# First-layer attention output transposed by VectorE through PSUM instead of by TensorE, and a beginning ordered by batches

## The edit

In the first layer all 16 batches now go through `turn_and_normalise` on VectorE, and its intermediate tile lies in the upper half of the output's PSUM bank instead of in SBUF. `o_turn`, `o_out`, `o_back` and `a_out` are left for batches 16 to 28 and 30. The value bias is no longer added by ScalarE; it is projected once and summed into the residual's bias. The first layer's output projection goes to the upper half of the O bank, so the next values wait for its reader. The beginning is taken batch by batch: K and Q of group 0 are made in halves, the norm of group 0 is applied by VectorE, K and Q of groups 1 to 3 are projected ahead of the turns of their step, TensorE's filler transposes go from 54 to 30, and the loads are reordered. All engines get separate orders for even and odd steps. The core of the diff:

```diff
+        LAST, LAST_G = N - 1, NG - 1
+        TURNED = [*range(NB), LAST - 2, LAST]
+        by_dve = lambda n: n in TURNED
+        by_pe = lambda n: any_batch(n) and not by_dve(n)
+        turned_by_dve = lambda n: sum(k <= n for k in TURNED)
+        turned_by_pe = lambda n: n + 1 - turned_by_dve(n)
...
                     pe.wait_ge(s_max, UN * LAST + n - LAST + 2)
                 if b == 0:
                     pe.wait_ge(s_vaug, G + 1)
-                if 0 < n < LAST - 1:
-                    pe.wait_ge(s_aT, n)
+                if by_dve(n - 1):
+                    pe.wait_ge(s_on, n)
+                elif 0 < n < LAST - 1:
+                    pe.wait_ge(s_aT, turned_by_pe(n - 1))
+                if n == 0:
+                    pe.wait_ge(s_bsum, 2)
+                if 2 <= n <= NB:
+                    pe.wait_ge(s_x2, (n - 2) // 2 + 1)
                 for xx in halves:
...
             def turn_xn(G):
                 pe.wait_ge(s_xn, G + 1)
-                if G >= 3:
-                    pe.wait_ge(s_x2, G - 2)
+                if G == 1:
+                    pe.wait_ge(s_k0_dve, 2)
...
+                mm(D_ps[0][:, 0:TG], wk, src_k, start=True, stop=True)
+                mm(D_ps[0][:, TG:2 * TG], wq, src_q, start=True, stop=True).then_inc(s_QK, 1)
+            def k_first(b, bank_act, bank_dve):
+                for bank in (bank_act, bank_dve):
+                    mm(bank, W(W_K), tT[:, half(b)], start=True, stop=True).then_inc(s_K0, 1)
+            def q_first(b):
+                if b == 1:
+                    pe.wait_ge(s_q0, 1)
+                mm(E_ps[:, half(b)], W(W_Q), tT[:, half(b)], start=True, stop=True).then_inc(s_Q0, 1)
             def v_project(m):
                 G = m + 1
                 if G == 0:
-                    pe.wait_ge(s_k0_act, 2)
-                    pe.wait_ge(s_k0_dve, 2)
+                    pe.wait_ge(s_k0_act, 4)
                     pe.wait_ge(s_w_v, 16)
...
                     else:
                         pe.wait_ge(s_max, UN * N - 1)
-                elif first_layer(G - 1):
+                elif G == NG0:
                     pe.wait_ge(s_hTa, G)
-                elif G > NG0:
-                    pe.wait_ge(s_y, G - NG0)
                 elif G == 0:
-                    pe.wait_ge(s_tT, 3)
-                    pe.wait_ge(s_w_0, 16)
+                    pe.wait_ge(s_w_go, 16)
                     pe.wait_ge(s_c[0], 16)
                 if G == NG0 // 2:
                     pe.wait_ge(s_c[1], 16)
-                if G < NG - 2:
-                    pe.wait_ge(s_aT, 2 * G + 2)
-                else:
-                    pe.wait_ge(s_aT, 2 * G + 1)
+                if first_layer(G):
+                    pe.wait_ge(s_aTt, 2 * G + 2)
+                else:
+                    pe.wait_ge(s_aT, turned_by_pe(2 * G + (G < NG - 2)))
                 for b in range(1 if G == NG - 2 else 2):
                     if first_layer(G):
                         mm(bank[:, half(b)], cT[:, (2 * G + b) * S:(2 * G + b + 1) * S], W(W_G), start=True, stop=False)
...
+                pe.wait_ge(s_w_go, 16)
                 pe.wait_ge(s_bv, 1)
-                mm(out, ident[:], x3b_all[:, g, half(b)], start=True, stop=False)
-                mm(out, bv_wide[:], W(W_O1), start=False, stop=False)
-            def attn_out_turned(n, out, done):
-                pe.wait_ge(s_aTt, 1 if n < LAST else 2)
-                mm(out, aT[:, n // 2 % 2, n % 2], W(W_O1T), start=False, stop=True).then_inc(done, 1)
...
                 for _ in range(count):
                     transpose(O_ps[:, half(0)], ident[:], ident[:])
-            pe.wait_ge(s_ident, 2)
-            keep_busy(28)
+            def start():
+                pe.wait_ge(s_ident, 2)
+                keep_busy(19)
+                turn_xn(0)
+                keep_busy(5)
+                pe.wait_ge(s_w_kq, 16)
+                pe.wait_ge(s_tT, 1)
+                k_first(0, D_ps[0][:, half(0)], D_ps[1][:, half(0)])
+                q_first(0)
+                pe.wait_ge(s_k0_act, 2)
+                k_first(1, D_ps[0][:, half(1)], O_ps[:, half(3)])
+                scores(0)
+                q_first(1)
             def early_step(n):
                 m, odd = divmod(n, 2)
-                if any_batch(n):
+                if n > 0:
                     scores(n)
-                if any_batch(n - 1):
                     turn(n - 1, 2)
-                if n == 0:
-                    v_project(-1)
                 if odd:
-                    if n > 0:
-                        v_project(m)
-                else:
+                    v_project(m)
+                    if first_layer(m - 1):
+                        attn_out(m - 1)
+                else:
+                    if n == 0:
+                        v_project(-1)
                     if first_layer(m + 1):
                         turn_xn(m + 1)
-                    if n == -2:
-                        keep_busy(5)
                     if n == 0:
-                        keep_busy(14)
+                        pe.wait_ge(s_k0_dve, 4)
+                        keep_busy(6)
+                        project_bv()
                     if first_layer(m - 3):
                         ff(m - 3, 0)
-                if any_batch(n - 2):
+                if by_pe(n - 2):
                     o_turn(n - 2)
-                if any_batch(n - 1):
+                if n > 0:
                     turn(n - 1, 3)
                 if odd and first_layer(m - 2):
                     hidden_a(m - 2)
                 elif not odd and first_layer(m - 3):
                     ff(m - 3, 1)
-                if any_batch(n - 2):
+                if by_pe(n - 2):
                     o_back(n - 2)
-                if any_batch(n):
-                    turn(n, 0)
-                    turn(n, 1)
+                if not odd and m < 3:
+                    qk(m + 1)
+                turn(n, 0)
+                turn(n, 1)
                 if odd:
                     if first_layer(m - 2):
                         hidden_b(m - 2)
-                    if any_group(m - 1):
+                    if m - 1 == NG0:
                         attn_out(m - 1)
                 else:
-                    if any_group(m + 1):
+                    if m >= 3:
                         qk(m + 1)
-                    if n == -2:
-                        keep_busy(7)
                     if any_group(m - 2):
                         turn_xn2(m - 2)
-                if any_batch(n - 1) and n + 1 < LATE:
+                if n > 0 and n + 1 < LATE:
...
                 act.wait_ge(s_oback, turned_by_pe(n))
-                if G >= 2:
-                    act.wait_ge(s_OP, G - 1)
-                A(aT[:, G % 2, b], out_bank(n)[:, half(0)], ACT.Identity, bias=col(BV if first_layer(G) else BV1)).then_inc(s_aT, 1)
+                act.wait_ge(s_OP, G - 1)
+                A(aT[:, G % 2, b], out_bank(n)[:, half(0)], ACT.Identity, bias=col(BV1)).then_inc(s_aT, 1)
             def norm_a(g):
...
             def turn_and_normalise(n):
                 G, b = divmod(n, 2)
-                k = 1 if n < LAST else 2
+                k = turned_by_dve(n)
+                o_t = out_bank(n)[:, TG:2 * TG]
                 dve.wait_ge(s_V, n + 1)
-                V.transpose(o_t[:].rearrange("p (q x e) -> p q x e", q=4, x=2),
+                V.transpose(o_t.rearrange("p (q x e) -> p q x e", q=4, x=2),
                             out_bank(n)[:, 0:NT * VW].rearrange("p (x q e) -> p q x e", x=2, q=4)).then_inc(s_ot, 1)
                 dve.wait_ge(s_ot, k)
-                ov = o_t[:].rearrange("p (t w) -> p t w", w=VW)[:, :, 0:2 * OW].rearrange("p t (y e) -> p t y e", e=OW)
+                ov = o_t.rearrange("p (t w) -> p t w", w=VW)[:, :, 0:2 * OW].rearrange("p t (y e) -> p t y e", e=OW)
                 rv = rden[:].rearrange("p (t y) -> p t y", y=2)
                 V.reciprocal(rv, ov[:, :, :, HD]).then_inc(s_rden, 1)
                 dve.wait_ge(s_rden, n + 1)
-                dve.wait_ge(s_oback, turned_by_pe(n - 1))
+                if n > NB:
+                    dve.wait_ge(s_oback, turned_by_pe(n - 1))
                 o_flat = o_n[:].rearrange("p h d -> p (h d)")
                 V.tensor_tensor(o_flat.rearrange("p (t y d) -> p t y d", y=2, d=HD), ov[:, :, :, 0:HD],
                                 rv.unsqueeze(3).to_broadcast([128, NT, 2, HD]), ALU.mult).then_inc(s_on, 1)
                 dve.wait_ge(s_on, n + 1)
-                dve.wait_ge(s_OP, G - 1)
+                if G >= 2:
+                    dve.wait_ge(s_OP, G - 1)
                 V.transpose(aT[:, G % 2, b], o_flat).then_inc(s_aTt, 1)
             def normalise(n):
                 dve.wait_ge(s_oturn, turned_by_pe(n))
-                if n == LAST - 1:
...
                     dve.wait_ge(s_x3b, g - 1)
                 V.tensor_tensor(x3[:, g % 2], D_ps[0][:, 0:TG], x2b[:, g % 2], ALU.add).then_inc(s_x3, 1)
-            def k0_out():
```

(218 more changed lines are left out.)

112 lines of the change are left out of this document (52 added, 60 removed).

## The program it belongs to

```python
# layer 0 (mask per batch)
tgt1 = layer_norm(tgt, g1, be1)
q, k, v = tgt1 @ Wq.T + bq, tgt1 @ Wk.T + bk, tgt1 @ Wv.T + bv      # 16 heads of 8
score = q @ k.T / sqrt(8) + (1 - mask) * -1e9
tgt = tgt + (softmax(score) @ v) @ Wo.T + bo
tgt = tgt + memory @ Wg.T + bg
tgt = tgt + relu(layer_norm(tgt, g2, be2) @ W1.T + b1) @ W2.T + b2
# layer 1 (query = result of layer 0, key_value = memory, no mask)
Q, K, V = query @ Wq1.T + bq1, memory @ Wk1.T + bk1, memory @ Wv1.T + bv1
output = (softmax(Q @ K.T / sqrt(8)) @ V) @ W_o.T + b_o
x = output + query
return (x - mu) / sqrt(var + 1e-5) * ln_gamma + ln_beta
```

## Where the time went without the edit

| what | before |
|---|---|
| time, median of 3 | 236.69 us |
| the profiled execution | 236.62 us |
| its span in the profile | 234.8 us |
| mean granted TensorE clock | 0.99 |
| PE busy | 222.5 us (95%) |
| PEld (weight loads) busy | 173.9 us (74%) |
| POOL busy | 180.6 us (77%) |
| DVE busy | 162.1 us (69%) |
| ACT busy | 152.6 us (65%) |
| chain that ended last | PE 88%, DVE 5%, ACT 2% |

### One profiled run, no edit

One profiled execution on the slowest core, in us unless ns is written; L12 is line 12 of the kernel. 1 busy time (PEld: TensorE's weight loads), 2 busy tenths in 40 slices (PEclk: granted clock), 3 DMA queues, 4 the chain that ended last, 5 costly groups with the idle time before them and its releaser, 6 DMA issues.

```text
span 234.8 us, 7494 instructions
## 1 busy us (share of the span) xinstructions
PE 222.5 (95%) x2434; PEld 173.9 (74%) x2434; DVE 162.1 (69%) x1262; ACT 152.6 (65%) x345; POOL 180.6 (77%) x232
## 2 busy tenths in 40 slices
PE   7978888999999999999999999999999999999992
PEld 7665665779887797878877798777677777777770
DVE  3276777667776686556755578567778888789882
ACT  2466656678767877677665775667666658584752
POOL 2879988968888888778876687576877978788941
PEclk9999999999999999999999999999999999999996
DMA  6502910000000000000000000000000100000002
GB/s 177 216 0 70 333 39 3 27 0 4 22 3 22 4 3 24 1 20 8 0 24 3 10 15 4 25 3 13 15 22 4 45 3 28 22 25 24 25 3 89
DMA packets 7670, 8.10 MB, mean 34 GB/s; under 512 B 1616, under 2 KB 6992, under 8 KB 7632
## 3 DMA queue, kind: packets, MB, share of 16 engines
q1 hardware_dynamic: 7344, 7.35, 9.5%
q10 hardware_dynamic: 288, 0.27, 0.4%
HBM read 4.60 MB, written 1.05 MB: 24 GB/s over the span
## 4 chain that ended last, share of the span: by engine, by line
PE 88%; DVE 5%; ACT 2%; issue 1%; DMA 1%; POOL 0%; POOLq 0%; ACTq 0%
PE E L279 17%; PE S L243 14%; PE O L260 13%; PE D L405 6%; PE D L279 4%; PE S L279 4%; PE D L357 3%; PE D L388 3%; PE D L397 3%; PE D L358 3%; PE O L285 3%; PE O L290 2%; DVE t_sb L779 2%; PE D L441 2%; PE D L440 2%; PE D L375 1%
## 5 line engine op out<-in xcount | busy, mean ns | idle before, releaser
L997 POOL TENSOR_TENSOR t_sb<-t_sb,mx 128x512 f32<-128x512 f32 x128 | 130.9, 1040 | 29.8 <-DVE t_sb L781 15.7
L594 ACT ACTIVATE p_sb<-E 128x512 f32<-128x512 f32 x85 | 50.7, 597 | 41.7 <-PE E L279 40.4
L779 DVE CUSTOM_DVE_ANT_0 t_sb<-S,mb 128x128 f32<-128x128 f32 x256 | 57.1, 285 | 25.4 <-PE S L243 25.4
L781 DVE TENSOR_SCALAR_CACHE_REDUCE t_sb<-S 128x128 f32<-128x128 f32 x256 | 56.1, 286 | 16.9 <-PE S L243 16.9
L279 PE MATMUL E<-ident,t_sb 128*128 128x128 f32 x340 | 52.7, 278 | 2.1 <-ACT p_sb L594 1.8
L279 PEld LDWEIGHTS E<-ident,t_sb 128*128 128x128 f32 x340 | 37.4, 141 | 21.1 <-issue 14.8
L243 PE MATMUL S<-kbd,q_sb 32*128 32x512 f32 x256 | 36.5, 639 | 0.0
L260 PE MATMUL O<-p_sb,v_aug 128*32 128x128 f32 x960 | 32.4, 276 | 0.0
L260 PEld LDWEIGHTS O<-p_sb,v_aug 128*32 128x32 f32 x960 | 24.4, 109 | 4.8 <-issue 3.3
L781 DVE DVE_READ_ACCUMULATOR t_sb<-S 128x1 f32 x256 | 21.2, 83 | 0.0
L779 DVE DVE_READ_ACCUMULATOR2_ANT mx<- 128x1 f32 x256 | 21.2, 83 | 0.0
(11 more groups left out here) (151 smaller groups left out, 373.5 us busy)
## 6 DMA issues: line engine op xcount, KB each, us to landing
kbd<-k_sb SPq DMA_DIRECT2D x60, 32.0 KB, 1.8
x_all<-in_x SPq DMA_DIRECT2D x8, 128.0 KB, 4.2
m_all<-in_mask SPq DMA_DIRECT2D x8, 128.0 KB, 4.3
cT<-in_ctxT SPq DMA_DIRECT2D x2, 512.0 KB, 6.3
out_dram<-y_out SPq DMA_DIRECT2D x7, 128.0 KB, 2.0
wT<-in_w SPq DMA_DIRECT2D x1, 640.0 KB, 7.0
wT<-in_w SPq DMA_DIRECT2D x1, 320.0 KB, 3.4
rep<-in_rows ACTq DMA_DIRECT2D x1, 256.0 KB, 4.4
```

The costliest lines, as they stand in the source:

```text
L594: A(p_sb[:, u % RP], turn_bank(n, r)[:], ACT.Exp).then_inc(s_exp, 1)
L779: last = V.tensor_tensor_reduce(t, s, mb[:, n % 2], 1.0, -3.4e38, ALU.add, ALU.max, top)
L781: last = V.tensor_scalar(t, s, 1.0, None, ALU.mult, ALU.max, accum_out=top)
L997: G_.tensor_tensor(t, t, mx[:, u % RT].unsqueeze(2).to_broadcast([128, UH, S]), ALU.subtract).then_inc(s_sub, 1)
```

## Measured

Run time went down by 2.3%.

The changed kernel takes 231.37 us against 236.65 us before (medians of 4 runs each); the ratio is 0.9772, 95% interval 0.9753 to 0.9791. It is faster by 5.3 us, less than the 8 us forecast, and inside the range. One of the four executions of the changed kernel took 234.71 us at a lower granted clock (0.98 against 0.99 to 1.00) and is left out of the ratio.

A forecast was written before the change was run, and what follows sets the result against it. TensorE was taken to bound the stretch where the change acts; 236.7 us less 8 for the transposes, plus 1.5 for waits, less 1.5 for the beginning gives 228.7 us, range 223.5 to 233.5.

The forecast's parts named there:

- TensorE bounds the first layer: Where the change acts, TensorE is the limit, busy 30.00 of 30 us from 60 to 90 us.
- The prediction's least step for GpSimd: First layer: GpSimd, busy 25.35 of 30 us, allows a step of 6.5 us at best.
- 0.5 us a batch for the transposes, 8 us in all: First layer: three transposes a batch leaving TensorE save 0.5 us in each of 16 batches, 8 us.
- The 1.5 us of waiting for VectorE that the prediction counted in: TensorE's waits for VectorE's result over thirteen batches, 20 to 120 us, counted into 0.78 us a batch.
- 1.5 us given back for waits behind VectorE: First layer: the scores' maxima wait behind the turning in VectorE's in-order queue, costing 1.5 us.
- The prediction's way to a slower kernel: VectorE's longer chain costs 0.6 us more than TensorE saves in each of 16 batches: about 239 us; slower 0.09.
- 0.8 to 1.1 us more on VectorE: First layer, per batch: VectorE takes two block transposes, 0.44 and 0.31 us, and a longer multiply; it fits.
- The 0.67 us that the prediction took as an average: VectorE's multiply after its own turning was said to take 0.67 us, against 0.29 in the old form.
- 1.5 us from the beginning: Start: beginning by halves and projecting group 1 sooner recover about 1.5 us of TensorE's idle time.
- The second layer and the end nearly untouched: After the first layer: the second layer was called nearly untouched and no term was put in the sum.

## Looking back

### Why the prediction was right, and which terms were off

**The outcome and its main cause.** The change made the kernel faster by 5.3 us, from 236.65 to 231.37 us (ratio 0.9772). The main cause is that the first layer's 16 batches no longer take three transposes each on TensorE, the engine that sets the pace there: with TensorE and ScalarE turning the first layer's output again and the rest of the change kept, the kernel took 236.47 us, and the stretch from the first scores to those of batch 18 grew by 5.04 us. The rest: 2.05 us from the new beginning and orders, 0.23 us from an earlier first score, less 0.21 us in the second layer and 1.81 us at the end: 5.04 + 2.05 + 0.23 - 0.21 - 1.81 = 5.3. The first score's 0.23 us is within its scatter: over six profiles of kernels with this beginning it came between 9.87 and 10.48 us, against 10.10 in the one profile before.

The forecast gain was 8 us. Against it, the transposes brought 3.0 us less, the 1.5 us set against them for waits did not come on top, the beginning brought 0.8 us more, and 2.0 us were lost in the second layer and at the end, where none was expected. So part of the misses cancelled, and a range of 10 us held the remaining 2.7.

**TensorE bounds the first layer: right, past the first steps.** Three filler transposes a batch on TensorE, with all else as changed, made that stretch 4.92 us longer, 0.10 us each, though the profile has weight loads waiting 10.5 us for GpSimd between 30 and 120 us. GpSimd, the busiest engine after TensorE (26.22 of 30 us from 60 to 90 us), has not taken over there. In the first steps it partly has: between 20 and 38 us the chain that ended last runs over GpSimd for 13.2 us. The prediction's least step for GpSimd, 6.5 us, is a little high: 25.35 of 30 us at a step of 7.5 us is 6.3 us.

**0.5 us a batch for the transposes, 8 us in all: the mechanism was right, the size was not.** The queue's time for a 128-column transpose is 0.11 us, visible in the timeline of before as the distance to the next instruction:

```profile
77.40 0.27 PE L290 MATMUL O<-ident,o_n 128*128 128x128 f32 x1
77.51 0.60 PE L279 MATMUL E<-ident,t_sb 128*128 128x128 f32 x4
```

The row says 0.27 us, but the next starts 0.11 us later; the rest is a tail that overlaps. Three make 0.33 us, and 0.32 was measured. The 1.5 us of waiting for VectorE that the prediction counted in were three waits before 60 us (0.35, 0.59 and 0.59 us), not a cost of each batch.

**1.5 us given back for waits behind VectorE: this step failed.** Two kernels can be compared: one with VectorE's new turning and three filler transposes a batch, which give TensorE its old load, and one with the first layer's output turned by TensorE and ScalarE as before. From the first scores to batch 18 they took 128.99 and 129.11 us, so over that stretch nothing was given back. Between batches 8 and 16 they took 60.56 and 60.16 us: there 0.05 us a batch is given back, net of ScalarE's two copies a batch, which the first kernel is spared. The changed kernel shows the same: two steps shrank by 0.56 us (15.07 to 14.51) where six transposes take 0.66. VectorE spent idle time instead: before the scores it idled 21.4 us between 30 and 120 us before and 6.8 after. The prediction's way to a slower kernel, steps that grow by 0.6 us through VectorE's longer chain, did not come: the steps shrank.

**0.8 to 1.1 us more on VectorE: at the low end.** The transposes took 0.46 and 0.31 us, and the multiply stayed at 0.29 us, as it reads its large input from PSUM. The 0.67 us that the prediction took as an average was 1.04 where GpSimd was at work and 0.29 where it was idle. With the intermediate in SBUF the multiply took 0.56 us on average and the first layer 1.36 us more. The Trainium skill (SBUF — State Buffer, section "SBUF: two separate sides") says that a VectorE instruction with two SBUF inputs and a GpSimd instruction that reads SBUF hold their shared ports in turn, each for its whole length. The trace agrees that the multiply is held until the other is done: one that began 0.08 us into a GpSimd instruction of 0.73 us took 0.80 us. But it ended 0.15 us after that instruction, less than the 0.29 us that it takes alone. The Trainium skill (VectorE: DVE Perf Modes, section "The three transpose paths") also states 311 ns for VectorE's transpose of 128x128 in bf16; the trace has 312 ns in float32.

**1.5 us from the beginning: somewhat low.** It brought 2.3 us (2.05 and 0.23), 1.88 of them between the scores of batches 0 and 1. With K and Q of groups 1 to 3 projected behind the turns of their step again, and nothing else undone, the kernel took 234.24 us; 2.6 us of its loss are three losses of 0.82 to 0.88 us in the first steps, where TensorE would otherwise wait. The parts don't add: this one is worth more where the transposes are gone, since the new beginning and orders as a whole gave 2.05 us with the output turned by TensorE.

**The second layer and the end nearly untouched: this step failed.** The end lost 1.8 us, a third of the net gain. The new condition for the values of a batch, to wait until VectorE has normalised the one before, took in batch 30 as well; its values write another bank, and started 5.77 us after the last scores instead of 4.02 us. With that wait alone removed the kernel took 229.61 us, and its end was 1.5 of the 1.8 us shorter; the other 0.3 us have no cause shown. The prediction put the end at nothing without trying the new condition on the last steps.

### What to carry to other kernels

Where an engine's queue bounds, price what leaves it by the distance between starts of neighbouring instructions, not by their mean length or the group's busy time; and before charging for work moved to another engine, see if that engine idles waiting for the bounding one. When a condition is rewritten in more general words, list for which steps its value changes: here one step of 32 cost 1.5 to 1.8 us, about a third of the net gain. Projections that must come anyway are best put where the bounding engine waits in the first steps.

### What the runs showed of the hardware

- VectorE can transpose from PSUM into the same PSUM bank at 0.46 us for 128x256 in float32, against 0.44 us into SBUF, and the multiply that reads the result from there wasn't held up by GpSimd: one that began 0.2 us into a GpSimd instruction of 0.73 us took 0.29 us.
- An idle weight loader isn't an idle TensorE: with 10.5 us of its waits for GpSimd between 30 and 120 us, three more transposes a batch still cost 0.10 us each. Most of these waits are a gap of 0.76 us in each step, and the kernel before has the same gap with no releaser named.
- The landing of one early load moves the whole kernel: where group 1 of x arrived for statistics at 6.6 instead of 6.0 us, the first scores came 0.6 us later, since VectorE's copy of K stands behind these statistics in its queue. It was so in two of the six profiles of kernels with this beginning, and by 0.4 us in a third; why the load lands later in some was not tried.
